# A residual stack on eight cores: feed-forward and quantised products in float32 instead of pairs of float16 products

### What is the reference?

```python
x = x + 0.5 * ffn(layernorm(x), w1, b1, w2, b2)      # binary weights
x = x + local_and_latent_attention(layernorm(x), ...)
x = x + 0.5 * ffn(layernorm(x), w1, b1, w2, b2)
x = x + 0.5 * quantised(layernorm(x), weight, ln_gamma, ln_beta)
x = x + attention_with_relative_positions(layernorm(x), ...)
x = x + 0.5 * quantised(layernorm(x), weight, ln_gamma, ln_beta)

def _binarize(w):
    return jnp.mean(jnp.abs(w), axis=1, keepdims=True) * jnp.sign(w)

def ffn(x, w1, b1, w2, b2):                           # 256 -> 1024 -> 256
    h = jnp.einsum('bsd,hd->bsh', x, _binarize(w1)) + b1
    h = jax.nn.gelu(h, approximate=False)
    return jnp.einsum('bsh,dh->bsd', h, _binarize(w2)) + b2

def quantised(x, weight, ln_gamma, ln_beta):
    mu, var = jnp.mean(x, axis=-1, keepdims=True), jnp.var(x, axis=-1, keepdims=True)
    xn = (x - mu) * jax.lax.rsqrt(var + 0.001) * ln_gamma + ln_beta
    beta = jnp.mean(jnp.abs(weight))
    w_q = jnp.clip(jnp.round(weight / (beta + 1e-5)), -1.0, 1.0)
    gamma = jnp.max(jnp.abs(xn))
    xq = jnp.clip(xn * 128.0 / gamma, -128.0 + 1e-5, 128.0 - 1e-5)
    return jnp.einsum('bsd,du->bsu', xq, w_q) * (gamma * beta / 128.0)
```

### What does the change do?

Both operands of the products become float32. The turned rows and the Gelu output are no longer split; the weights (`sw1T`, `sw2T`, `ternary`) are stored as float32. Each pair of float16 products becomes one product. The turned rows are copied from PSUM by one engine: the first by ScalarE, the others by VectorE. Float32 weights take more SBUF, and so a few buffers of other phases now share memory with buffers that are free by then (`loc`, `DT`, `xo`).

```diff
@@ -115,7 +115,4 @@
         xn = sb("xn", [P, 2, CT, D])
-        xhi = sb("xhi", [P, 2, KD, CW], F16)
-        xlo = sb("xlo", [P, 2, KD, CW], F16)
+        xT = sb("xT", [P, 2, KD, CW])
         h = sb("h", [P, NB, CW])
-        hhi = sb("hhi", [P, NB, CW], F16)
-        hlo = sb("hlo", [P, NB, CW], F16)
         y = sb("y", [P, CT, D])
@@ -131,3 +128,3 @@
 
-        s = sems(nc, G, f"ffn{r}", "Y_half sd rstd xn xT xhi xlo xb H h hhi hlo Y scaled out sums stat abs2 bcast a2h "
+        s = sems(nc, G, f"ffn{r}", "Y_half sd rstd xn turned xT_act xT_dve xb H h Y scaled out sums stat abs2 bcast a2h "
                  "eps zero ident ones x_in0 x_in1 w1_in0 w1_in1 w2_in0 w2_in1 b1_in b2_in gb_in signs1 signs2 abs1 a1_sum a1 b2h seen0 seen1")
@@ -175,3 +172,3 @@
                     nc.gpsimd.tensor_scalar(G.b2h[:, :], G.b2h[:, :], 0.5, None, ALU.mult).then_inc(s["b2h"], 1)
-                    pool.wait_ge(s["hlo"], MH - 2)
+                    pool.wait_ge(s["h"], MH - 2)
                 beside.gpsimd(pool, G)
@@ -194,9 +191,2 @@
 
-            def high_part(i, k):
-                act.wait_ge(s["xT"], i * KD + k + 1)
-
-                if i >= 2 and k == 0:
-                    act.wait_ge(s["H"], (i - 1) * MH)
-                nc.scalar.activation(xhi[:, i % 2, k, :], turned(i, k), ACT.Copy).then_inc(s["xhi"], 1)
-
             if r == 0:
@@ -210,4 +200,4 @@
                 root(1)
-            for k in range(KD):
-                high_part(0, k)
+            act.wait_ge(s["turned"], 1)
+            nc.scalar.activation(xT[:, 0, 0, :], turned(0, 0), ACT.Copy).then_inc(s["xT_act"], 1)
             if r == 0:
@@ -227,14 +217,7 @@
                 if n >= NB:
-                    act.wait_ge(s["hlo"], n - NB + 1)
+                    act.wait_ge(s["Y"], n - NB + 1)
                 nc.scalar.activation(h[:, n % NB, :], psH[:, n % NB, :], ACT.Gelu, bias=G.b1[:, m:m + 1],
                                      scale=G.a1[:, m:m + 1]).then_inc(s["h"], 1)
-                act.wait_ge(s["h"], n + 1)
-
-                if n >= NB:
-                    act.wait_ge(s["Y"], n - NB + 1)
-                nc.scalar.activation(hhi[:, n % NB, :], h[:, n % NB, :], ACT.Copy).then_inc(s["hhi"], 1)
                 if r == 0 and n in (1, 3, 5):
                     signs2((n + 1) // 2)
-                if m in (3, 5) and i + 1 < NC:
-                    high_part(i + 1, m // 5)
                 if r == 0 and n == 7:
@@ -276,4 +259,2 @@
                     g = i * CT + t
-                    if i >= 2 and t == 0:
-                        dve.wait_ge(s["xT"], (i - 1) * KD)
                     nc.vector.tensor_scalar(xn[:, i % 2, t, :], G.x[:, g, :], G.mv[:, g, 0:1], rstd[:, g:g + 1],
@@ -281,6 +262,5 @@
 
-            def low_part(i, k):
-                dve.wait_ge(s["xhi"], i * KD + k + 1)
-                nc.vector.tensor_tensor(xlo[:, i % 2, k, :], turned(i, k), xhi[:, i % 2, k, :],
-                                        ALU.subtract).then_inc(s["xlo"], 1)
+            def turned_x(i, k):
+                dve.wait_ge(s["turned"], i * KD + k + 1)
+                nc.vector.tensor_copy(xT[:, i, k, :], turned(i, k)).then_inc(s["xT_dve"], 1)
@@ -357,4 +337,3 @@
                 magnitudes(0)
-            for k in range(KD):
-                low_part(0, k)
+            turned_x(0, 1)
             if r == 0:
@@ -368,9 +347,2 @@
                 i, m = divmod(n, MH)
-                if m in (0, 2) and i + 2 < NC:
-                    normalise(i + 2, (m, m + 1))
-                dve.wait_ge(s["hhi"], n + 1)
-                if n >= NB:
-                    dve.wait_ge(s["Y"], n - NB + 1)
-                nc.vector.tensor_tensor(hlo[:, n % NB, :], h[:, n % NB, :], hhi[:, n % NB, :],
-                                        ALU.subtract).then_inc(s["hlo"], 1)
                 if m == (1 if r == 1 else 6):
@@ -385,4 +357,4 @@
                     beside.vector_ternary(dve, psY[:, 1, 3, 0:1], G)
-                if m in (3, 5) and i + 1 < NC:
-                    low_part(i + 1, m // 5)
+                if n in (3, 5):
+                    turned_x(1, n // 5)
                 if i >= 1:
@@ -406,7 +378,8 @@
                 for k in range(KD):
-                    if m == 0:
-                        pe.wait_ge(s["xlo"], i * KD + k + 1)
-                    for part, x in enumerate((xhi, xlo)):
-                        last = nc.tensor.matmul(psH[:, n % NB, :], G.sw1T[:, k, m * P:m * P + P], x[:, i % 2, k, :],
-                                                start=(k + part == 0), stop=(k == KD - 1 and part == 1))
+                    if n == 0 and k == 0:
+                        pe.wait_ge(s["xT_act"], 1)
+                    elif m == 0:
+                        pe.wait_ge(s["xT_dve"], i * KD + k)
+                    last = nc.tensor.matmul(psH[:, n % NB, :], G.sw1T[:, k, m * P:m * P + P], xT[:, i, k, :],
+                                            start=k == 0, stop=k == KD - 1)
                 last.then_inc(s["H"], 1)
@@ -416,5 +389,2 @@
 
-                if m == 0 and i >= 2:
-                    pe.wait_ge(s["scaled"], 2 * (i - 1))
-
                 if r == 0 and n == MH:
@@ -425,8 +395,6 @@
                     pe.wait_ge(s["signs2"], n // 2 + 1)
-                pe.wait_ge(s["hlo"], n + 1)
+                pe.wait_ge(s["h"], n + 1)
                 for t in range(CT):
-                    for part, x in enumerate((hhi, hlo)):
-                        last = nc.tensor.matmul(psY[:, i % 2, t, :], x[:, n % NB, t * P:t * P + P], G.sw2T[:, m, :],
-                                                start=(m + part + t % 2 == 0), stop=(m == MH - 1 and part == 1),
-                                                skip_group_check=True)
+                    last = nc.tensor.matmul(psY[:, i % 2, t, :], h[:, n % NB, t * P:t * P + P], G.sw2T[:, m, :],
+                                            start=(m + t % 2 == 0), stop=m == MH - 1, skip_group_check=True)
                 last.then_inc(s["Y"], 1)
@@ -434,4 +402,6 @@
             def transposed(i, k):
-                if i > 0:
-                    pe.wait_ge(s["xlo"], i * KD + k)
+                if i > 0 and k == 0:
+                    pe.wait_ge(s["xT_act"], 1)
+                if i > 0 and k == 1:
+                    pe.wait_ge(s["xT_dve"], 2)
                 for t in range(CT):
@@ -440,3 +410,3 @@
                                                G.ident[:, :])
-                last.then_inc(s["xT"], 1)
+                last.then_inc(s["turned"], 1)
@@ -467,4 +437,2 @@
                     hidden(n + NB)
-                if m == MH - 1 and i + 2 < NC:
-                    transposed(i + 2, 0)
                 if m == 2 and i + 1 < NC:
@@ -477,10 +445,10 @@
                     nc.tensor.matmul(psY[:, 1, 2, :], G.ones[:, :], G.aw2[:, :], start=True, stop=True).then_inc(s["bcast"], 1)
-            pe.wait_ge(s["hlo"], NN)
             for half in range(2):
                 for n in range(NN - LATE, NN):
+                    if half == 0:
+                        pe.wait_ge(s["h"], n + 1)
                     for t in (2 * half, 2 * half + 1):
-                        for part, x in enumerate((hhi, hlo)):
-                            last = nc.tensor.matmul(psY[:, (NC - 1) % 2, t, :], x[:, n % NB, t * P:t * P + P],
-                                                    G.sw2T[:, n % MH, :], start=False, stop=(n == NN - 1 and part == 1),
-                                                    skip_group_check=True)
+                        last = nc.tensor.matmul(psY[:, (NC - 1) % 2, t, :], h[:, n % NB, t * P:t * P + P],
+                                                G.sw2T[:, n % MH, :], start=False, stop=n == NN - 1,
+                                                skip_group_check=True)
                 last.then_inc(s["Y_half"], 1)
@@ -692,3 +660,3 @@
         ri = sb("ri", [P, 2, 4, 4])
-        loc = sb("loc", [P, TPB, D])
+        loc = xn
         rcp = sb("rcp", [P, 2, 512])
@@ -1354,4 +1322,2 @@
         xT = sb("xT", [P, NJ, KD, PW])
-        xhi = sb("xhi", [P, NJ, KD, PW], F16)
-        xlo = sb("xlo", [P, NJ, KD, PW], F16)
         sums = sb("sums", [P, NT, 6])
@@ -1359,4 +1325,4 @@
         psY = ps("psY", [P, 4, 2, D])
-        s = sems(nc, G, f"bit{r}", "sd scl xn xT xTev floor tmax max1 maxT most wide osc gi bounded clipped_hi "
-                 "scaled clipped xhi xlo Y out sums stat")
+        s = sems(nc, G, f"bit{r}", "sd scl xn xT xTev floor tmax max1 maxT most wide osc gi bounded clipped_dve "
+                 "scaled clipped_act Y out sums stat")
         block = ctx.enter_context(nc.Block())
@@ -1404,5 +1370,2 @@
                 nc.scalar.activation(xT[:, j, :, :], xT[:, j, :, :], ACT.Copy, scale=gi[:, :]).then_inc(s["scaled"], 1)
-            for j in range(1, NJ, 2):
-                act.wait_ge(s["clipped"], j // 2 + 1)
-                nc.scalar.activation(xhi[:, j, :, :], xT[:, j, :, :], ACT.Copy).then_inc(s["xhi"], 1)
@@ -1436,3 +1399,3 @@
```

(40 more changed lines are left out.)

### What does the profiler show before the change?

One profiled execution on the slowest core, in us unless ns is written; L12 is line 12 of the kernel. 1 busy time (PEld: TensorE's weight loads), 2 busy tenths in 40 slices (PEclk: granted clock), 3 DMA queues, 4 the chain that ended last, 5 costly groups with the idle time before them and its releaser, 6 DMA issues. The chain is left out here.

```text
span 500.1 us, 14247 instructions; the slowest of 8 cores (491.0 to 500.1 us)
## 1 busy us (share of the span) xinstructions
PE 405.4 (81%) x6006; PEld 268.0 (54%) x6006; DVE 329.1 (66%) x562; ACT 225.8 (45%) x342; POOL 137.4 (27%) x216
## 2 busy tenths in 40 slices
PE   1997498768999598635899999967599989998964
PEld 1765355333467455423677998844355455554442
DVE  3788873767856779979587332489567868881054
ACT  2697134103553386531122213033267667777922
POOL 2043381000000059310914120005542444344000
PEclk9999599879999899976699999977559989999995
DMA  7600059900300050000043357487530464412001
GB/s 196 227 2 2 0 74 134 131 3 8 81 3 3 1 184 2 0 1 1 7 140 113 89 99 161 108 193 198 153 99 35 134 161 117 124 57 76 3 0 42
DMA packets 50730, 39.51 MB, mean 79 GB/s; under 512 B 29830, under 2 KB 47084, under 8 KB 50604
## 3 DMA queue, kind: packets, MB, share of 16 engines
q1 hardware_dynamic: 49388, 32.33, 29.2%
q0 software_dynamic: 1280, 6.29, 3.3%
HBM read 20.37 MB, written 12.93 MB: 67 GB/s over the span
## 5 line engine op out<-in xcount | busy, mean ns | idle before, releaser
L2403 DVE TENSOR_REDUCE a1c_nm<-a1c_S 128x1 f32<-128x1024 f32 x58 | 68.8, 1218 | 16.1 <-PE a1c_S L2457 16.0
L2330 ACT ACTIVATE a1c_PT<-a1c_ST 128x1024 f32<-128x1024 f32 x51 | 52.2, 1023 | 11.9 <-PE a1c_ST L2457 11.8
L1965 DVE TENSOR_TENSOR a1b_G<-a1b_k,a1b_G 64x512 f32<-64x512 f32 x24 | 16.5, 689 | 32.1 <-PE a1b_k L1974 32.1
L2348 ACT ACTIVATE a1c_Pb<-a1c_S,a1c_nm 128x192 f32<-128x192 f32 (+1 forms) x58 | 24.0, 415 | 28.6 <-DVE a1c_nm L2403 28.6
L2274 POOL DMA_DIRECT2D a_band<-a1c_Pb x16 | 9.1, 566 | 95.6 <-ACT a1c_Pb L2348 95.6
L374 DVE TENSOR_TENSOR f_hlo<-f_h,f_hhi 128x512 f16<-128x512 f32 x32 | 29.8, 936 | 8.2 <-ACT f_hhi L235 7.9
L2283 POOL TENSOR_TENSOR a1c_lt<-a1c_lt 128x256 f32<-128x256 f32 (+5 forms) x56 | 31.7, 566 | 4.4
L2393 DVE COPY a1c_PbT<-a1c_T 96x512 f32<-96x512 f32 x32 | 21.9, 684 | 15.0 <-PE a1c_T L2489 14.8
L1613 POOL TENSOR_SCALAR a1p_edged<-a1p_edged 128x256 f32<-128x256 f32 x1 | 1.0, 1024 | 103.9 <-DMA a1p_blk<-in_blk_dram 103.9
L2457 PE MATMUL a1c_S<-a1c_KR,a1c_Q 54*32 54x512 f16 (+14 forms) x434 | 26.9, 376 | 3.3 <-ACT a1c_Pb L2348 2.3
L229 ACT ACTIVATE f_h<-f_psH,b,a 128x512 f32<-128x512 f32 x32 | 24.7, 773 | 9.7 <-PE f_psH L410 9.6
(11 more groups left out here) (380 smaller groups left out, 1057.2 us busy)
## 6 DMA issues: line engine op xcount, KB each, us to landing
a_band<-a1c_Pb POOLq DMA_DIRECT2D x16, 384.0 KB, 3.4
a_bias<-a1b_G SPq DMA_DIRECT2D x8, 384.0 KB, 5.8
a1c_Dt<-a_band SPq DMA_DIRECT2D x16, 126.0 KB, 2.7
a1c_Q<-a_qk SPq DMA_DIRECT2D x24, 64.0 KB
a1c_KL<-a_qk SPq DMA_DIRECT2D x24, 64.0 KB
a1c_KR<-a_qk SPq DMA_DIRECT2D x24, 64.0 KB
a1c_Gx<-a_bias SPq DMA_DIRECT2D x16, 96.0 KB, 2.5
a1c_Gx<-a_bias SPq DMA_DIRECT2D x16, 80.0 KB, 2.3
```

Source lines behind the costliest of these rows:

```text
L2330: nc.scalar.activation(PT[:, q % 8, :, :], place(q), ACT.Exp).then_inc(s["exp"], 1)
L2348: nc.scalar.activation(Pb[:, band_slot(t), w0:GW], own_scores(t)[:, I * P - 32 + w0:I * P - 32 + GW], ACT.Exp, bias=nm[:, n % 2, col:col + ...
L2403: nc.vector.tensor_reduce(nm[:, n % 2, col:col + 1], own_scores(t), AX.X, ALU.max, negate=True).then_inc(s["max"], 1)
```

### How long did it take before?

| | |
|---|---|
| time, median of 3 runs | 504.33 us (503.47 to 514.84) |
| the profiled execution's own time | 501.92 us |
| its span on the slowest core (core 3) | 500.1 us |
| spans of the eight cores | 491.0 to 500.1 us |
| TensorE busy | 405.4 us, 81% |
| VectorE busy | 329.1 us, 66% |
| ScalarE busy | 225.8 us, 45% |
| GpSimd busy | 137.4 us, 27% |
| first feed-forward, first hidden to last down product | about 16 to 51 us |
| second feed-forward, the same | about 176 to 211 us |
| products of the two quantised phases | from 225.5 us; up to 496.4 us |

### Faster or slower?

New time over old: 1.0891, so slower.

| | before | after |
|---|---|---|
| time, median | 505.57 us (4 runs, 503.47 to 514.84) | 549.78 us (4 runs, 549.28 to 550.59) |
| the profiled execution's own time | 501.92 us | 550.17 us |
| span of the slowest core | 500.1 us (core 3) | 548.4 us (core 6) |
| TensorE busy | 405.4 us, 81% | 466.7 us, 85% |
| VectorE busy | 329.1 us, 66% | 295.3 us, 54% |

The changed kernel is slower: ratio 1.0891, 95% interval 1.0841 to 1.0941. On the slowest core of each, VectorE and ScalarE lost 34 and 24 us of work, and TensorE gained 61 us. The medians differ by 44.2 us, the profiled executions by 48.3 us. In some executions of either kernel some cores show a mean granted clock near 0.85 in place of 0.88 to 0.92, and take longer.

The account below looks back on a forecast made before the run. The prediction took TensorE to set the pace in the feed-forwards and to become the limit in the quantised phases. It summed 504.3 + 24 + 25 + 5 = 558 us, range 548 to 567 us.

Parts of the forecast that it names:

- the price of a pass: Feed-forwards on TensorE: one float32 product costs about twice its two float16 products; step 1.72 to 3.45 us, +28 us each.
- the waits given back: Feed-forwards: TensorE's waits for low parts disappear, some 4 us in the first, 3 us in the second, leaving +24 and +25 us.
- The quantised phases: First and last quantised phases: at about half clock TensorE becomes the limit instead of VectorE; +2.5 us for each.
- The other side: Float32 product streams in one pass, cheap as two float16 parts; only conversions and waits go: about 494 us; over 2% faster: 0.02.
- The sum: Whole kernel: 504.3 + 24 + 25 + 5 = 558 us, between 548 and 567 us; slower by over 2%: 0.96.

### Why was the prediction right: the price of a pass was right, the waits given back were under-counted?

**The main cause.** The change made the kernel slower because a float32 product of 128 x 128 weights holds TensorE as long as four float16 products of the same shape, and it replaced two. A feed-forward step (one hidden tile and its down product) went from 1.74 to 3.44 us, and TensorE was already the limit there. With float16 operands (the low parts left out) and four products in place of one float32 product, the step took 3.47 us, and the whole kernel on core 3, at nearly the same mean clock (0.902 and 0.905), 545.1 us against 546.7 us. With only the feed-forwards put back to pairs of float16 products, the kernel took 4.7 us more than the one before on cores of the same clock level, which is about what the two quantised phases cost there (+1.3 and +2.1 us on core 3).

**The price, step by step.** The forecast was 3.45 us for a step and +28 us for each feed-forward, read from one float32 product of 256 columns that held TensorE for 0.44 us in the kernel before. Measured: 3.44 us; 16 steps x (3.44 - 1.74) = 27.2 us. The Trainium skill, "FP8 and Floating Point Precision", section "TensorE Precision Notes", says that true float32 takes four passes through the array. The trace agrees: two records for a product, each as long as two float16 passes.

**The weight loads.** A float32 weight load takes 190 ns in the records of this kernel against 98 ns in float16. The Trainium skill, "TensorE: Matmul & The Clock Gate", section "Weight-path perf modes", says that the fast load is on when the number of weights is 128 and the type is not FP32, which agrees with these two numbers. The longer load cost nothing here: the records of loads overlap those of the products before them, which start 0.21 us or more apart, and four float16 passes with loads of 98 ns were no faster.

**What was given back: the mis-sized term.** The forecast gave back 4 us in the first feed-forward and 3 us in the second, as waits for the low parts, for +24 and +25 us. Measured on core 3: +23.8 and +20.2 us. Of the 27.2 us, 3.4 and 7.0 us came back. In the second feed-forward this was under-counted by 4 us. Groups of core 3 between 176 and 211.5 us in the kernel before:

```profile
L374 DVE TENSOR_TENSOR f_hlo<-f_h,f_hhi 128x512 f16<-128x512 f32 x16 | 16.8, 1059 | 2.5 <-ACT f_hhi L235 2.3
L429 PE MATMUL f_psY<-sw2T,f_hhi 128*128 128x256 f16 x56 | 13.1, 274 | 2.3 <-DVE f_hlo L374 2.2
...
L483 PE MATMUL f_psY<-sw2T,f_hhi 128*128 128x256 f16 x8 | 1.8, 273 | 2.1 <-DVE f_hlo L374 2.1
```

The low part took 1,059 ns on average, where the shortest took 669 ns, and TensorE waited 4.3 us for it; in all its idle time in this phase fell by 5.8 us with the change. In the first feed-forward the total was right partly by luck. Its idle time fell by 2.7 us, all of it the wait before the last two steps, and not by 4 us. The rest came from the clock, which the forecast did not count there: after that wait the granted clock fell to 0.50, and the last two steps' products took 2.8 us where 1.7 us is their time at full clock. The group of half of these products over the first 60 us, and a window in their midst:

```profile
L483 PE MATMUL f_psY<-sw2T,f_hhi 128*128 128x256 f16 x8 | 2.8, 367 | 2.7 <-DVE f_hlo L374 2.7
...
51.00:52.00 1.00, 1.00 (x7) 0.69 (x6) 0.41 (x1) 0.00 (x0) 0.00 (x0) 0.50 0.00 0
```

In the changed kernel there is no such wait, and the clock is 1.00 over the whole phase.

At 3.44 us a step these waits are gone whether or not the conversions are done: with all conversions kept and TensorE's float16 passes doubled, the first feed-forward took 65.8 us against 65.0 us in the changed kernel, and the second, at the same lower clock, 76.6 against 75.4 us. Only as long as TensorE's passes stayed at two were the conversions worth more: with them left out, the two feed-forwards together took 7.0 us less on one core and 13.3 us less on another.

**The quantised phases.** The forecast was +2.5 us for each, TensorE becoming the limit at half clock. Measured: +1.7 us in the first and +2.6 us in the last on core 3. The last phase in the changed kernel:

```profile
537.15 6.17 PE L1454 MATMUL b_psY<-ternary,b_xT 128*128 128x256 f32 x16 [1.24 <-DVE b_xT L1404]
541.04 0.75 DVE L1409 SCALAR_TENSOR_TENSOR xo<-b_psY,b_osc,xo 128x512 f32<-128x512 f32 x1 [3.61 <-PE b_psY L1454]
```

VectorE has finished its conversions and sits idle 3.61 us for TensorE, whose clock was 0.50 until 541 us and 0.76 after. The forecast mechanism is there. In the first phase the clock over the products was 0.76 (0.65 before the change), so that the four pairs took 10.2 us, where 3.4 us for each at half clock would be 13.6 us. On three of the eight cores, with a clock of 0.79 over the phase, it took 20.6 or 20.7 us, as long as before the change.

**The other side.** The forecast named a float32 product as cheap as its two float16 parts, with 494 us; its own 7 us of waits give 497 us, and no number is given for the other 3 us. It did not happen. What it would have brought is measured: with two float16 products in place of each float32 product of the feed-forwards, and no conversions (the low parts left out), the fastest run took 494.8 us, and cores of the same clock level took 7.4 us less than in the kernel before.

**The sum.** 558 us was forecast and 549.78 us measured, inside the range of 548 to 567 us. The change was forecast at +54 us. Between the profiled executions it was 48.3 us, and 47.9 us when both kernels ran again, on cores of the same clock level. The parts of these 47.9 us follow from the same comparison in the other runs: +4.7 us with only the quantised phases changed (forecast +5), -12.1 us for the conversions and their waits at two passes (forecast -7), +55.3 us for four passes in place of two (forecast +56). The runs were made at different times, so these parts are good to a microsecond or two. The term that was off is what was given back. The medians differ by only 44.2 us, since the base was slower than the profiled execution: 54 was added to a median of 504.33 us, where the profiled execution before had 501.92 us, while after the change the median (549.78) and the profiled execution (550.17) agree. That is 2.8 us of the miss, beside the 5.7 us between +54 and +48.3.

### What carries over to other kernels?

Before float16 high and low parts are given up for one float32 product, find a float32 product in the trace, with full weights, and take the distance between starts: here 0.44 us for 256 columns, four times a float16 pass. If the engine that gets the longer product is the limit, count the step on it, and then give back all waits of that engine in that phase, also those that no later work of the change would touch, since a slower limit hides everything shorter than itself. Look also at the clock behind each wait: here a wait of 2.7 us was followed by products at half clock. What the other engines save (34 and 24 us of busy time here) buys next to nothing in that case.

### What did the runs show of the hardware?

VectorE's subtraction of two SBUF tiles (`f_hlo`, 128x512) took 669 to 1,521 ns in the kernel before. Its length goes with GpSimd's work. These are the subtractions of the first feed-forward on core 3 from 20 to 33 us, where GpSimd was busy 1.00 of 13 us, and from 33.5 to 41 us, where it was busy 7.04 of 7.5 us (minimum, median, maximum):

```profile
L374 DVE TENSOR_TENSOR f_hlo<-f_h,f_hhi x7: 680/693/724, 20.8 to 32.3; 128x512 f16<-128x512 f32 x7
...
L374 DVE TENSOR_TENSOR f_hlo<-f_h,f_hhi x4: 768/897/1520, 34.4 to 39.4; 128x512 f16<-128x512 f32 x4
```

In the second feed-forward the two before GpSimd starts (180.3 us) took 0.69 us each, and the nine from 182 to 200 us 1,277 ns in the median. GpSimd's own split of the attention weights in the first feed-forward, the same work in both kernels, was slower beside VectorE's subtractions. Groups of core 3, before (20 to 52 us) and after (20 to 76 us):

```profile
L596 POOL TENSOR_TENSOR a_all_l<-a_weights,a_all_h 128x448 f16<-128x448 f32 x4 | 5.3, 1330 | 0.3
L595 POOL CAST a_all_h<-a_weights 128x448 f16<-128x448 f32 x4 | 3.6, 900 | 0.3
```

```profile
L564 POOL TENSOR_TENSOR a_all_l<-a_weights,a_all_h 128x448 f16<-128x448 f32 x4 | 4.1, 1035 | 0.3
L563 POOL CAST a_all_h<-a_weights 128x448 f16<-128x448 f32 x4 | 2.2, 557 | 0.3
```

With VectorE's subtractions gone, the cast fell from 900 to 557 ns and the subtraction from 1,330 to 1,035 ns. The Trainium skill, "GPSIMD Engine Reference", section "1. Specifications", says that GpSimd shares its SBUF interfaces with VectorE and contends with instructions that have two SBUF inputs, which agrees. So the long low parts of the second feed-forward go with GpSimd's work (busy 9.03 of 10 us from 182 us); no run took that work away, and how much of TensorE's 4.3 us of waits it accounts for stays open.

A lower granted clock showed in two phases. In the changed kernel's second series of runs, cores with a mean clock of 0.86 to 0.88 had 0.77 to 0.79 in the local attention (119 to 121 us, against 113 and 114 us on the two cores at 0.91 in the same execution) and 0.83 or 0.84 in the second feed-forward (75.0 to 75.8 us against 66.5 and 66.6 us). The first feed-forward had 0.98 to 1.00 and took 64.3 to 65.7 us on all eight. The median of that series was 563.06 us in place of 549.78 us. With two float16 products in place of each float32 one, and no conversions, the lower clock cost the second feed-forward 4 to 6 us (45.0 to 46.1 us against 39.7 and 41.4 us): less in time than the 9 us of the float32 kernel. What brings that clock is left open; it came with both operand types.
